# A graph network's sparse and dense rows: four dense groups at another level, weights at the head of a block, engine orders laid anew

## The diff under test

`BESIDE` gives level 0 five dense iterations with 6 edge groups each instead of four with 7, and level 5 four with 7 instead of five with 6: 36 dense groups in all as before. The edge weights and index arithmetic, which had a block of their own ahead of level 0, become a prologue of VectorE and ScalarE inside the block of level 0, and the light weights likewise inside the block of level 5. In the first block the fills of `carry_in` come after the other fills, and the first loads wait for two fills instead of nine. All due times of `FOLLOW`, `BESIDE_PLANS` and of five of the six `UPDATE_PLANS` get new numbers. The arithmetic stays the same.

```diff
-BESIDE = {0: (4, 7), 1: (5, 6), 3: (5, 6), 4: (5, 6), 5: (5, 6)}
+BESIDE = {0: (5, 6), 1: (5, 6), 3: (5, 6), 4: (5, 6), 5: (4, 7)}
...
-FOLLOW = {0: (848, 342, 80, 346, 87), 1: (1099, 497, 124, 500, 126), 3: (790, 341, 83, 359, 84),
-          4: (695, 434, 133, 585, 105), 5: (828, 418, 172, 640, 437)}
+FOLLOW = {0: (786, 390, 99, 398, 97), 1: (651, 511, 132, 523, 138), 3: (710, 329, 107, 397, 89),
+          4: (368, 444, 200, 501, 227), 5: (829, 475, 167, 973, 465)}
 BESIDE_PLANS = {
...
-    4: "carry1 1182 carry2 1210 carry3 1288 carry4 1369 carry5 1299 gask 266 weigh 295 gsum 399 gcopy 464 "
+    4: "carry1 1049 carry2 1142 carry3 1201 carry4 1214 carry5 1096 gask 232 weigh 299 gsum 399 gcopy 464 "
...
 UPDATE_PLANS = {
-    0: "turn_r 0 gather 50 centre1 208 square1 285 sum1 338 root1 428 norm1 479 turn1 544 exp1 557 "
-       "affine1 618 fold1 702 elu1 758 turn_y 909 rows_y 960",
+    0: "turn_r 23 gather 27 centre1 265 square1 272 sum1 282 root1 441 norm1 497 turn1 662 exp1 595 "
+       "affine1 670 fold1 665 elu1 919 turn_y 957 rows_y 994",
...
-    5: "turn_r 0 gather 60 centre1 130 square1 400 sum1 440 root1 480 norm1 520",
+    5: "turn_r 80 gather 73 centre1 253 square1 468 sum1 406 root1 543 norm1 492",
...
             def _(sp):
-                sp.wait_ge(filled, 5 + US)
+                sp.wait_ge(filled, 2)
...
                 pool.memset(bias3[:, :, :], 0.0).then_inc(filled, 1)
-                for j in range(US):
-                    pool.memset(carry_in[j][:, :, :], 0.0).then_inc(filled, 1)
...
                 pool.memset(eps_t[:, 1:2], EPS * EPS).then_inc(pool_done, 1)
+                for j in range(US):
+                    pool.memset(carry_in[j][:, :, :], 0.0).then_inc(filled, 1)
...
+        prologues = {0: edge_weights, 5: light_weights}
         for level in range(6):
             if level in BESIDE:
-                gather_then_update(nc, locals(), level, weights[level], tables[level], dst_tables)
+                gather_then_update(nc, locals(), level, weights[level], tables[level], dst_tables, prologues.get(level))
...
-            if level == 4:
-                light_weights(nc, locals())
...
+def light_weights(nc, env, ctx, sem):
 
     info, tmp, w_light = env["info"], env["tmp"], env["w_light"]
...
+    v, a = sem("light_dve"), sem("light_act")
+
+    def vector(dve):
+        dve.tensor_scalar(w_light[:, :], info[:, 1, :, 2], 1.0, None, ALU.max).then_inc(v, 1)
+        dve.wait_ge(v, 1)
+        dve.tensor_tensor(tmp[:, 1, :], info[:, 0, :, 2], w_light[:, :], ALU.mult).then_inc(v, 1)
+        dve.wait_ge(a, 2)
...
+        weigh_first = prologue(nc, env, ctx, sem) if prologue else None
         block = ctx.enter_context(nc.Block())
...
         @block.vector
         def _(dve):
+            if weigh_first:
+                weigh_first[0](dve)
+
...
         @block.scalar
         def _(act):
+            if weigh_first:
+                weigh_first[1](act)
+
```

More of the change, by code:

```diff
@@ L711, in _ @@
                 sp.wait_ge(split_out, 16)
+                sp.wait_ge(filled, 5)
                 sp.dma_start(bias3[0:3].rearrange("k b d -> k (b d)"), bias_dram).then_inc(split_in, 16)
@@ L786, in _ @@
                             ins.then_inc(dve_done, 1)
-                dve.wait_ge(filled, 5 + US)
+                dve.wait_ge(filled, 3)
                 dve.tensor_tensor(same[:, :, 1:P], ids_f[:, 1, :, 1:P], ids_f[:, 1, :, 0:P - 1], ALU.is_equal
@@ L1165, in gnn_kernel @@
         first_part.close()
[L1166 to L1207, removed]
-                                         op0=ALU.mult, op1=ALU.add).then_inc(v, 1)
-                dve.wait_ge(v, 17)
-                dve.tensor_tensor(first_src, first_src, edge_no[:, :], ALU.subtract).then_inc(v, 1)
-                dve.wait_ge(v, 18)
-                dve.tensor_tensor(first_src, first_src, tmp[:, 2, :], ALU.mult).then_inc(v, 1)
-                dve.wait_ge(v, 19)
-                dve.tensor_tensor(first_src, first_src, edge_no[:, :], ALU.add).then_inc(v, 1)
-                dve.wait_ge(v, 20)
-                dve.tensor_copy(idx_lvl[:, :], first_src).then_inc(v, 1)
-                dve.wait_ge(a, 2)
-                dve.tensor_tensor(w_gcn[:, :], tmp[:, 0, :], wP[:, :], ALU.mult).then_inc(v, 1)
-            @block.scalar
-            def _(act):
-                act.wait_ge(v, 1)
-                act.activation(tmp[:, 0, :], tmp[:, 0, :], ACT.Ln).then_inc(a, 1)
-                act.wait_ge(a, 1)
-                act.activation(tmp[:, 0, :], tmp[:, 0, :], ACT.Exp, scale=-0.5).then_inc(a, 1)
@@ L1236, in gnn_kernel, with edge_weights, scalar @@
                 update_rows(nc, locals(), level, dst_tables)
-            if level == 4:
-                light_weights(nc, locals())
-def light_weights(nc, env):
-    info, tmp, w_light = env["info"], env["tmp"], env["w_light"]
-    with ExitStack() as ctx:
-        sem = phase_semaphores(nc, ctx, "_light")
-        v, a = sem("light_dve"), sem("light_act")
-        block = ctx.enter_context(nc.Block())
-        @block.vector
-        def _(dve):
-            dve.tensor_scalar(w_light[:, :], info[:, 1, :, 2], 1.0, None, ALU.max).then_inc(v, 1)
-            dve.wait_ge(v, 1)
-            dve.tensor_tensor(tmp[:, 1, :], info[:, 0, :, 2], w_light[:, :], ALU.mult).then_inc(v, 1)
-        @block.scalar
-        def _(act):
-            act.wait_ge(v, 2)
-            act.activation(tmp[:, 1, :], tmp[:, 1, :], ACT.Ln).then_inc(a, 1)
-            act.wait_ge(a, 1)
-            act.activation(w_light[:, :], tmp[:, 1, :], ACT.Exp, scale=-0.5).then_inc(a, 1)
+def edge_weights(nc, env, ctx, sem):
+    (starts, in_deg, tmp, w_mean, edge_no, info, dstP, idx_out, idx_lvl, w_gcn, wP, ET, HI, EP) = (
+        env[k] for k in ("starts", "in_deg", "tmp", "w_mean", "edge_no", "info", "dstP",
+                         "idx_out", "idx_lvl", "w_gcn", "wP", "ET", "HI", "EP"))
+    v, a = sem("wt_dve"), sem("wt_act")
+    SEVENTH = 2 ** 16 // G + 1
+    assert all(t * SEVENTH >> 16 == t // G and t * SEVENTH < 2 ** 24 for t in range(ET))
+    at_i = ctx.enter_context(nc.sbuf_tensor("at_i", [P, 3, ET], I32))
+    at_f = ctx.enter_context(nc.sbuf_tensor("at_f", [P, 2, ET], F32))
+    out_src, in_src, first_src = info[:, 0, :, 2], info[:, 0, :, 1], info[:, 0, :, 0]
+    def vector(dve):
+        dve.tensor_tensor(tmp[:, 0, :], out_src, in_deg[:, :], ALU.mult).then_inc(v, 1)
+        dve.reciprocal(w_mean[:, :], in_deg[:, :]).then_inc(v, 1)
+        dve.tensor_scalar(starts[:, :], starts[:, :], -float(4 * HI * LO), float(4 * HI * LO), ALU.mult,
+                          ALU.add).then_inc(v, 1)
+        dve.tensor_scalar(tmp[:, 2, :], in_src, 0.5, None, ALU.is_gt).then_inc(v, 1)
+        dve.tensor_scalar(edge_no[:, :], edge_no[:, :], float(EP), None, ALU.add).then_inc(v, 1)
+        dve.tensor_copy(at_i[:, 0, :], first_src).then_inc(v, 1)
+        dve.wait_ge(v, 6)
+        dve.tensor_tensor(starts[:, :], starts[:, :], dstP[:, :], ALU.add).then_inc(v, 1)
+        dve.tensor_scalar(at_i[:, 1, :], at_i[:, 0, :], P - 1, None, ALU.bitwise_and).then_inc(v, 1)
+        dve.tensor_scalar(at_i[:, 2, :], at_i[:, 0, :], P.bit_length() - 1, None, ALU.logical_shift_right
+                          ).then_inc(v, 1)
+        dve.wait_ge(v, 9)
+        dve.tensor_copy(idx_out[:, :], starts[:, :]).then_inc(v, 1)
+        dve.tensor_copy(at_f[:, :, :], at_i[:, 1:3, :]).then_inc(v, 1)
+        dve.wait_ge(v, 11)
+        dve.scalar_tensor_tensor(out=first_src, in0=at_f[:, 0, :], scalar=float(G), in1=at_f[:, 1, :],
+                                 op0=ALU.mult, op1=ALU.add).then_inc(v, 1)
+        dve.tensor_scalar(at_f[:, 1, :], at_f[:, 1, :], float(SEVENTH), None, ALU.mult).then_inc(v, 1)
+        dve.wait_ge(v, 13)
+        dve.tensor_copy(at_i[:, 0, :], at_f[:, 1, :]).then_inc(v, 1)
+        dve.wait_ge(v, 14)
+        dve.tensor_scalar(at_i[:, 0, :], at_i[:, 0, :], 16, None, ALU.logical_shift_right).then_inc(v, 1)
+        dve.wait_ge(v, 15)
+        dve.tensor_copy(at_f[:, 0, :], at_i[:, 0, :]).then_inc(v, 1)
+        dve.wait_ge(v, 16)
+        dve.scalar_tensor_tensor(out=first_src, in0=at_f[:, 0, :], scalar=float(GW - G), in1=first_src,
+                                 op0=ALU.mult, op1=ALU.add).then_inc(v, 1)
+        dve.wait_ge(v, 17)
+        dve.tensor_tensor(first_src, first_src, edge_no[:, :], ALU.subtract).then_inc(v, 1)
+        dve.wait_ge(v, 18)
+        dve.tensor_tensor(first_src, first_src, tmp[:, 2, :], ALU.mult).then_inc(v, 1)
+        dve.wait_ge(v, 19)
+        dve.tensor_tensor(first_src, first_src, edge_no[:, :], ALU.add).then_inc(v, 1)
+        dve.wait_ge(v, 20)
+        dve.tensor_copy(idx_lvl[:, :], first_src).then_inc(v, 1)
+        dve.wait_ge(a, 2)
+        dve.tensor_tensor(w_gcn[:, :], tmp[:, 0, :], wP[:, :], ALU.mult).then_inc(v, 1)
+        dve.wait_ge(v, 22)
+    def scalar(act):
+        act.wait_ge(v, 1)
+        act.activation(tmp[:, 0, :], tmp[:, 0, :], ACT.Ln).then_inc(a, 1)
+        act.wait_ge(a, 1)
```

(18 more changed lines are left out.)

## What the kernel has to compute

```python
edge_index = jnp.stack([src, dst])
edge_index_t = jnp.stack([src, dst], axis=1)
x = _layernorm(x + _L0_gnn_ref(x, edge_index, edge_weight, L0_gnn_ln_gamma, L0_gnn_ln_beta), axis=-1)
x = _layernorm(x + _L1_gnn_ref(x, edge_attr_128, edge_index_t, L1_gnn_W_obj, L1_gnn_b_obj, L1_gnn_W_rel, L1_gnn_b_rel), axis=-1)
x = _layernorm(x + _L2_gnn_ref(x, edge_index, ...), axis=-1)
x = _layernorm(x + _L3_gnn_ref(x, edge_index), axis=-1)
```

## The kernel as it stood

| | |
|---|---|
| median of 3 | 4001.34 us (3997.2 to 4002.31) |
| the profiled execution | 3987.92 us, span 3986.0 us, granted clock 0.934 |
| PE busy | 3217.3 us (81%) |
| DVE busy | 2817.5 us (71%) |
| ACT busy | 2415.5 us (61%) |
| POOL busy | 2343.2 us (59%) |
| `LDWEIGHTS` and `MATMUL`, each | 24692 |

### One profiled run, no edit

How to read it: one execution, slowest core, us unless ns; L and a number is a source line. 1 busy time by engine, 2 the same in 40 slices (tenths; PEclk the granted TensorE clock), 3 DMA queues, 4 the chain that set the end, 5 groups by cost and what they waited for, 6 DMA issues and landing times. The chain is left out here.

```text
span 3986.0 us, 67720 instructions
## 1 busy us (share of the span) xinstructions
PE 3217.3 (81%) x24692; PEld 2863.7 (72%) x24692; DVE 2817.5 (71%) x3601; ACT 2415.5 (61%) x3788; POOL 2343.2 (59%) x2097
## 2 busy tenths in 40 slices
PE   5968899958878699788699668998889987899652
PEld 5956777747768588677699657886578877788552
DVE  6967788848877588778355678883288876888531
ACT  0037799937757588677366238884488843788210
POOL 5774678737743577122666437773177731774476
PEclk9978999979999899999899889999899998999875
DMA  2343577647767455375688675647656496564541
GB/s 71 100 141 111 195 252 246 220 172 262 269 244 271 151 186 190 134 262 204 195 255 250 207 274 173 199 139 247 217 180 199 134 337 252 172 196 139 191 148 52
DMA packets 310954, 780.75 MB, mean 196 GB/s; under 512 B 73823, under 2 KB 102705, under 8 KB 310712
## 3 DMA queue, kind: packets, MB, share of 16 engines
q1 hardware_dynamic: 245112, 667.11, 47.5%
q0 software_dynamic: 62720, 101.20, 10.7%
q10 hardware_dynamic: 2880, 9.18, 0.6%
HBM read 467.64 MB, written 312.10 MB: 196 GB/s over the span
## 5 line engine op out<-in xcount | busy, mean ns | idle before, releaser
L1414 POOL DMA_INDIRECT ring<-level,idx_lvl x784 | 866.0, 1105 | 563.8 <-POOLq L266 326.1
L494 DVE TENSOR_REDUCE small<-buf 128x7 f32<-128x896 f32 x560 | 602.7, 1083 | 362.8 <-ACT buf L427 326.7
L360 PEld LDWEIGHTS psum<-center,buf 128*128 128x128 f32 x5880 | 707.0, 197 | 151.0 <-issue 82.2
L360 PE MATMUL psum<-center,buf 128*128 128x128 f32 x5880 | 743.9, 283 | 88.5 <-ACT buf L422 72.3
L351 PE MATMUL psum<-ident,buf 128*128 128x128 f32 x4312 | 583.5, 283 | 252.0 <-DMA buf<-in_x_dram 92.8
L351 PEld LDWEIGHTS psum<-ident,buf 128*128 128x128 f32 x4312 | 494.9, 145 | 307.2 <-DVE buf L488 100.6
L455 ACT ACTIVATE buf<-psum,cols 128x896 f32<-128x896 f32 x560 | 595.9, 1098 | 90.6 <-PE psum L351 89.5
L427 ACT ACTIVATE buf<-psum 128x896 f32<-128x896 f32 x420 | 383.5, 916 | 249.6 <-PE psum L360 248.1
L488 DVE TENSOR_TENSOR buf<-psum,small 128x896 f32<-128x896 f32 x448 | 479.8, 1082 | 35.4 <-ACT small L447 34.1
L515 DVE SCALAR_TENSOR_TENSOR buf<-buf 128x896 f32<-128x896 f32 x252 | 270.7, 1087 | 86.3 <-ACT buf L455 85.2
L2032 DVE TENSOR_TENSOR buf<-psum,extra 128x896 f32<-128x896 f32 x168 | 182.5, 1086 | 192.0 <-PE psum L1901 117.0
(11 more groups left out here) (207 smaller groups left out, 6083.9 us busy)
## 6 DMA issues: line engine op xcount, KB each, us to landing
level<-buf SPq DMA_DIRECT2D x280, 448.0 KB, 3.2
extra<-sums SPq DMA_DIRECT2D x168, 448.0 KB, 4.8
buf<-level SPq DMA_DIRECT2D x168, 448.0 KB, 5.5
sums<-extra SPq DMA_DIRECT2D x140, 448.0 KB, 6.1
buf<-in_x_dram SPq DMA_DIRECT2D x112, 448.0 KB, 5.3
out_dram<-buf SPq DMA_DIRECT2D x112, 448.0 KB, 2.9
extra<-match SPq DMA_DIRECT2D x105, 448.0 KB, 5.5
ring<-match SPq DMA_DIRECT2D x35, 448.0 KB
```

Source lines behind the costliest of these rows:

```text
L360: mm = pe.matmul(ps(j)[:, at], B(j, k)[:, at], m, start=not bias, stop=not bias or last_of_bank(t))
L494: step(dve.tensor_reduce(small[:, j, 4 if last else 0, :], wide(B(j, 5 if last and not source else 2)), AX_X, ALU.add))
L1414: pool.indirect_dma_start(out=rows[n % IN][:, k * P:(k + 1) * P], out_offset=None, in_=table, in_offset=bass.IndirectOffsetOnAxis(ap=idx_l ...
```

## Expected

Bound by TensorE in gathers, hand-overs in updates and at block heads, GpSimd at the very end. Savings 24 + 5 + 18 = 47 us took 4001 to about 3954 us, range 3905 to 3988.

## Timing with the edit

Change in run time: -1.2%.

The changed kernel took 3952.08 us, median of four runs (3945.94 to 3954.78), against 3999.46 us before (3997.2 to 4002.31): 47.4 us less, ratio 0.9879 with a 95% interval of 0.9862 to 0.9896. The profiled execution took 3950.47 us with a span of 3948.8 us. The two profiled spans lie only 37.2 us apart, since the profiled execution of the kernel before (3987.92 us) was 11.5 us under that kernel's median.

A forecast was written before the change was run, and what follows sets the result against it.

The forecast's parts named there:

- Heads: At block heads: carry_in fills 6.19 us, edge weights some 12 us, light weights 6 us saved; sum 24 us.
- The fills of 6.19 us: At the kernel's start: first loads wait 6.19 us behind four fills of carry_in, and now do not.
- The move: Dense iterations: level 0 +59 us, level 5 -55 us, costing 4 us at unchanged rates; booked as -5 us.
- a thinner DMA load: Level 0: DMA share of 0.82 thins out with 6 edge groups per iteration, so its rate rises a little.
- Orders: Five levels: fitted orders close waits, first update iterations start earlier; 3 to 4 us each, 18 us saved.
- The way to the other side: Updates' early steps block ready gather work: 10 us lost at five levels, 4 at the move; 4031 us, slower 0.05.
- The end: Last 196 scatters, 252 us from first to last start at 983 ns each, start earlier and do not shrink.

## Review

### Why the prediction was right in its sum and where its steps missed

I predicted 3954 us; 3952.08 us was measured, 47.4 us less than before. The main cause is waits closed at fixed places, with no engine's work made less: heads of blocks (with them alone the kernel took 3975.38 us, 23 us less), engine orders fitted to levels 1, 3 and 4 (alone 3978.45 us, 20 us less) and the four groups moved with orders for their two levels (3985.68 us, 13 us less by the medians, 11 by the ratio). By the ratios, 22, 21 and 11 us make 54, about the 48 of the whole within their intervals of 5 to 8 us each. The traces before and after, 37.2 us apart, give the heads 19 us, levels 1, 3 and 4 together 9, and levels 0 and 5 together 10, with 1 us lost elsewhere.

- **Heads, forecast 24 us: the mechanism was right, two terms were too large and one too small.** I had counted a barrier's idle time as saved. The traces show it in its place, 4.82 us ahead of level 0 (4.81 before) and 4.03 us ahead of level 5 (4.03 before), because it belongs to the end of the block before. What goes is only the stretch from the weights' first operation to the next loads: 8.9 us (12 forecast) and 2.3 us (6 forecast). The fills of 6.19 us gave 7.5 us. That makes 18.7 us, and the prologue cost level 0 nothing.
- **The move, forecast +59 us at level 0, -55 us at level 5, booked as -5 us: the net was near by luck, the step failed.** I took matmuls per us as belonging to the level. They went with the edge groups in an iteration instead. Level 0 rose from 464 to about 500 matmuls in 70 us once it had 6 groups, and level 5 fell from 500 to between 446 and 484 with 7. So level 0's gather grew by 25 us and level 5's shrank by 33 us: the one term 34 us too large, the other 22, and the errors nearly cancel. Nor was it a thinner DMA load that made level 0 faster, as I had argued: its DMA share was 0.82 before and 0.80 after. The sum also started from TensorE as the bound of the gathers, which with 7 groups it is not.
- **Why 7 groups are slow.** An iteration with 7 edge groups has 49 row gathers for GpSimd. 196 of them take 274 us at level 5, 1.40 us each, which is 69 us an iteration, against 59 us with 6 groups. At 500 matmuls in 70 us an iteration with 6 groups (444 matmuls) takes 62 us, so GpSimd keeps up; one with 7 (458) would take 64, so GpSimd is the slower. Level 5 with 7 groups took 293.0 to 294.9 us in four kernels with two different orders. With the gathers replaced by straight loads of rows lying side by side, the stage fell from 294.9 to 281.8 us and its rate came back to 489 to 498 in 70 us. That shows that the gathers hold level 5 after. For level 0 before no run takes them out, but the waits point the same way: there the gathers took 281 us, 70 us an iteration (276 us was what I had read for four), and SyncE's queue, which stores the gathered rows and also loads the edge rows, waited 14.2 to 24.9 us for them in the three kernels with 7 groups at level 0 and at most 0.3 us in the kernels with 6. The Trainium skill, in "GPSIMD Engine Reference", section "Key points", calls GpSimd the only option for indirect DMAs. The trace agrees as far as it goes, since all 196 of them are on POOL at 0.94 us and a gap of 0.30 us for most.
- **Orders, forecast 18 us spread over five levels: right in kind, and the spread was wrong.** At level 1 some 6 us and at level 3 some 4 us came out of the traces, at level 4 one (7.7 us won in its gather, 6.7 lost in its update), at level 0's update none (181.0 to 183.0 us). For the move the order was a condition and no extra. With the old order of level 5 at level 0 the kernel took 4088.49 us, 90 us more than before, because the stage that loads the edge rows came 29 thousandths of an iteration ahead of their use and VectorE waited 86.0 us for them. (The same stage has GpSimd's gathers of target rows and their stores; how much each counted isn't separated.) With the due time of that one stage moved from 266 to 118 it took 3996.72 us, the same as before within 6 us. So the move alone, well ordered but not fitted, shows no gain; fitting the two levels gained about 11 us, of which 7.8 stand in level 0's gather.
- **The way to the other side** that I had named, new orders that put steps of the update ahead of the carry's DMA and so lose time, 4031 us, did not come. The real danger of the orders was another one, loads asked for too late at the one level that has them on the in-order queue, and it was worth 92 us.
- **The end, forecast unchanged in length: right.** The scatters took 251 us in both kernels and started 37 us earlier.

So the total came out in part by luck. Heads were 5 us too high. The move and the orders of its two levels, 5 and some 7 us of the forecast, gave 11, out of parts that I had sized wrongly in both directions. The orders of levels 1, 3 and 4, some 11 of the 18 us forecast, gave between 11 us (traces) and 21 us (times); that stays open.

### What to carry to other kernels

When work is moved between stages, cost it by the engine that paces each stage at the new mix, here GpSimd's gathers per iteration, and not by a rate read from the stage as it stands. A static order made for one stage can't be lent to another that fetches by another queue: look at the distance between asking and using for each load. Merging a small block into its neighbour saves its body, while the idle time at the barrier behind the block before stays.

### What the runs showed that I had not expected

- One due time of one stage, 148 thousandths of an iteration, moved the kernel by 92 us (4088.49 to 3996.72 us); level 0's gather went from 422.8 to 329.0 us, and the granted clock in two stretches of it from 0.93 and 0.85 to 1.00 in both.
- GpSimd's gathers at level 5 kept their pace of 1.40 us each: 3366.0 to 3640.1 us with five dense iterations beside them, 3366.3 to 3639.7 with four. The Trainium skill, in "DMA: Bandwidth & Descriptors", section "SWDGE vs HWDGE vs iDMA", has a GpSimd core compute the descriptors of such transfers in software. The traces agree in that GpSimd is busy for each of them, 0.94 us at the median, and they can't show what it does in that time.
- In the changed kernel with level 5's rows loaded straight on SyncE's queue instead of gathered, the same bytes were not much of a burden for the rest: level 5's DMA share was 0.55 to 0.59 with them and 0.58 to 0.59 with gathers.
